# A graph-convolution kernel: first chunks of the next batch built inside the mix, a rearranged start, and eight sums of batch 0 formed on TensorE

### What does this kernel compute?

```python
# x (8, 2048, 64), adj (8, 2048, 2048), U (2048, 16), all float32
Ws = 0.5 * (adj + jnp.swapaxes(adj, -1, -2))
A = jax.nn.sigmoid(U @ U.T)
K = Ws * A[None, :, :]
deg = jnp.maximum(K.sum(axis=-1), 1e-12)
d = jax.lax.rsqrt(deg)
K = K * d[:, :, None] * d[:, None, :]
x = layernorm(x + w_scale * jnp.einsum('bnm,bmc->bnc', K, x))
support = jnp.einsum('bnf,fo->bno', x, weight)
x = layernorm(x + jnp.einsum('bmn,bmo->bno', adj, support) + bias)
```

### What was edited?

Three things are changed. (1) In batches 1 to 7 the first four chunks (adds, gates and multiplies) and the first two pieces of the spread before them move from the window to the end of the mix; VectorE does those chunks between its two calls of `norm0`; four next rows are loaded earlier, in between the second load of this batch, and the spread's order takes row 0 before row 8. (2) At the start, batch 0's rows are loaded square by square (the triangle that the chunks need first), the first chunks' sums are formed while U is split and turned, the copies of U's turned stacks go by halves on both engines, and the small constants are loaded later, by SyncE's queue. (3) In batch 0, the sum of a chunk in `ON_TENSOR` is formed in PSUM by a matmul of the chunk with the identity, on which the transposed blocks are accumulated; ScalarE writes its gate to SBUF, and VectorE only multiplies.

```diff
...
 EARLY = 4
+IN_MIX = 2
 LEAD = 8
 
 
-BEHIND = (2, 2, 1, 2, 1, 2, 1, 2, 1, 1, 2, 1, 1, 1)
+BEHIND = (2, 2, 2, 2, 2, 1, 1, 2, 2, 1, 1, 0)
 BY_ONES = 2
-CLEAR_AT = 1
+FIRST = 4
+IN_TURN = 3
+SUMS_AHEAD = 7
+ON_TENSOR = (10, 13, 16, 19, 22, 25, 28, 34)
 KT = 8
...
             ("rows", 0, [0, 1, 2, 3, 15]),
             ("rows", 1, [0]),
             diagonals(8),
+            ("turn_y",),
             ("rows", 1, [1]),
-            turn((3, 2), (2, 3), (3, 3)), ("turn_y",),
+            turn((3, 2), (2, 3), (3, 3)),
             ("rows", 1, [12, 2]),
             turn((2, 4), (3, 4), (2, 5)),
             ("rows", 1, [13, 3]),
@@ -97,19 +102,23 @@
             turn((2, 7), (3, 7), (3, 8)),
             ("rows", 1, [5, 6]),
             turn((3, 9), (3, 10), (3, 11)),
-            ("rows", 1, [7, 8, 9, 10, 11, 15])]
+            ("rows", 1, [7]), ("piece", 0), ("rows", 1, [8]), ("piece", 1),
+            ("build", [0, 1, 2], [0, 1]),
+            ("rows", 1, [9, 10]),
+            ("build", [3], [2, 3]),
+            ("rows", 1, [11, 15])]
 
 
 def chunk_groups(chunks):
 
-    return [[0]] + [list(range(c, c + 3)) for c in range(1, len(chunks), 3)]
...
 def window_plan(T, chunks):
 
-    n = LEAD
+    n = IN_MIX + LEAD
     groups = chunk_groups(chunks)
-    plan = [("piece", 0), ("piece", 1), ("turn", 0)] + [("piece", k) for k in range(2, n)]
+    plan = [("piece", IN_MIX), ("turn", 0)] + [("piece", k) for k in range(IN_MIX + 1, n)]
...
-    spread_order = list(range(EARLY, T)) + list(range(EARLY))
+    spread_order = list(range(EARLY, HALF)) + [0] + list(range(HALF, T)) + list(range(1, EARLY))
+    next_order = [row for row in spread_order if row >= EARLY]
...
+        return sum(1 for k in range(c + 1) if k not in ON_TENSOR) if b == 0 else BY_HAND + NCH * (b - 1) + c + 1
...
         turn_banks = [ps_t[:, 0, :], ps_t[:, 1, :], ps_c[:, :]]
-        gate_banks = [ps_a[:, 0, :], ps_a[:, 1, :], ps_v[:, :]]
-
-        def by_tile(ps):
-
-            return ps[:, :, :].rearrange("p b n -> p (b n)").bitcast(BF16).rearrange("q (t p) -> q p t", t=T)
+
+        def gate_bank(c):
+
+            if c < FIRST:
+                return (ps_a[:, 0, :], ps_v[:, :])[c % 2]
+            return (ps_a[:, 0, :], ps_a[:, 1, :], ps_v[:, :])[(c - FIRST) % 3]
...
+                if not last:
+                    load_next(b, t, par, 0)
                 sp.wait_ge(y_ready, PHASES * b + PHASES)
-                for row in range(HALF, T):
-                    load_again(b, par, row, HALF, CHUNK * (row // CHUNK + 1))
+                for k, row in enumerate(range(HALF, T, 2)):
+                    for near in (row, row + 1):
+                        load_again(b, par, near, HALF, CHUNK * (near // CHUNK + 1))
+                    if not last and k < IN_TURN:
+                        load_next(b, t, par, 1 + k)
...
-                sp.wait_ge(row_used, T * b + n + 1)
-                load_row(b + 1, t + par, 1 - par, spread_order[n])
+                row = next_order[n]
...
             sp.dma_start(u_in, u.rearrange("(p t) r -> p t r", p=P)).then_inc(u_in_done, 16)
-            for row in range(T):
-                load_row(0, 0, 0, row)
+            for g in range(G):
+                for row in range(CHUNK * g):
+                    sp.dma_start(rows[:, row, g * CW:(g + 1) * CW],
+                                 adj_rows[0, row][:, g * CW:(g + 1) * CW]).then_inc(square_in[g], 16)
+                for row in range(CHUNK * g, CHUNK * g + CHUNK):
+                    load_again(0, 0, row, 0, CHUNK * (g + 1))
+            sp.wait_ge(weight_zero, 1)
+            for q in range(2):
+                half = slice(C * q, C * q + C)
+                sp.dma_start(weight2[half, half], weight).then_inc(const_in, 16)
+            sp.dma_start(bias_b[:, 0, :], bias.partition_broadcast(P)).then_inc(const_in, 16)
+            sp.dma_start(scale_b[:, :], w_scale.partition_broadcast(P)).then_inc(const_in, 16)
             sp.dma_start(xs[:, 0], x_tiles[0]).then_inc(x_in[0], 16)
...
+                if b == 0 and j % CHUNK == 0 and j and g == 0:
+                    pe.wait_ge(square_in[j // CHUNK], 16 * j)
                 if first_of_row[j] == c:
                     pe.wait_ge(adj_in[place(j, par)], loads(j, b, t, 1))
-                if c >= 3:
-                    pe.wait_ge(sum_done, NCH * b + c - 2)
+                summed = b == 0 and c in ON_TENSOR
+                if b == 0 and c - 3 in ON_TENSOR:
+                    pe.wait_ge(k_done, c - 2)
+                elif c >= 3:
+                    pe.wait_ge(sum_done, sums_by(b, c - 3))
+                elif b > 0:
+                    pe.wait_ge(kt_done, NU * (b - 1) + done_by[NE - 3 + c])
+                if summed:
+                    pe.matmul(bank[:, 0:w], ident[:, :], rows[:, place(j, par), g * CW:g * CW + w],
+                              start=True, stop=False, skip_group_check=True)
                 for k, i in enumerate(blocks):
-                    last = pe.transpose(bank[:, k * P:(k + 1) * P],
-                                        rows[:, place(i, par), j * P:(j + 1) * P], ident[:, :])
+                    turned, block = bank[:, k * P:(k + 1) * P], rows[:, place(i, par), j * P:(j + 1) * P]
+                    if summed:
+                        last = pe.matmul(turned, block, ident[:, :], start=False, stop=True, skip_group_check=True)
+                    else:
+                        last = pe.transpose(turned, block, ident[:, :])
...
                 j, g, blocks = chunks[c]
                 w = P * len(blocks)
-                if c >= 3:
+                if c in (2, 3, 4):
+                    pe.wait_ge(k_done, NCH * b + c - 1)
+                elif c >= 6:
                     pe.wait_ge(k_done, NCH * b + c - 2)
-                elif b > 0:
-                    if c < 2:
+                if b > 0:
+                    if c == 0:
+                        pe.wait_ge(y_out, PHASES * (b - 1) + 1)
+                    elif c == 1:
+                        pe.wait_ge(n0_step, N0_STEPS * PHASES * (b - 1) + Y_READ)
+                    elif c == 5:
                         pe.wait_ge(y_out, PHASES * b)
-                    else:
+                    elif c == 6:
                         pe.wait_ge(n0_step, N0_STEPS * (PHASES * b - 1) + Y_READ)
-                pe.matmul(gate_banks[c % 3][:, 0:w], u_left[:, j * P:(j + 1) * P], u_right[:, g * CW:g * CW + w],
+                pe.matmul(gate_bank(c)[:, 0:w], u_left[:, j * P:(j + 1) * P], u_right[:, g * CW:g * CW + w],
...
                     elif step[0] == "turn_y":
                         turn_y(b, 0)
+                    elif step[0] == "piece":
+                        piece(b, b // 2, par, step[1])
+                    elif step[0] == "build":
+                        if b < B - 1:
+                            for c in step[1]:
+                                build_chunk(b + 1, b // 2 + par, 1 - par, c)
+                            for c in step[2]:
+                                gate_chunk(b + 1, c)
...
                 else:
                     pe.wait_ge(n0_step, N0_STEPS * (PHASES * b + phase - 1) + Y_READ)
+                    if b < B - 1:
+                        pe.wait_ge(k_done, NCH * (b + 1) + FIRST)
...
-            pe.wait_ge(const_set, 4)
+            def turn_stack(e, ps):
+                for half in range(2):
+                    for tt in range(T // 2):
+                        last = pe.transpose(ps[:, half, :].bitcast(BF16)[:, tt * P:(tt + 1) * P],
+                                            u_stack[:, e, half * T // 2 + tt].rearrange("p s r -> p (s r)"), ident_b[:, :])
+                    last.then_inc(u_turned, 1)
+
+            pe.wait_ge(ident_1, 1)
+            for c in range(3):
+                build_chunk(0, 0, 0, c)
+            pe.wait_ge(const_set, 3)
...
-            for e, ps in enumerate((ps_a, ps_t)):
-                target = ps[:, :, :].rearrange("p b n -> p (b n)").bitcast(BF16)
-                if e == 1:
-                    pe.wait_ge(u_split, 5 + 3)
-                for tt in range(T):
-                    last = pe.transpose(target[:, tt * P:(tt + 1) * P],
-                                        u_stack[:, e, tt].rearrange("p s r -> p (s r)"), ident_b[:, :])
-                last.then_inc(u_turned, 1)
-            pe.wait_ge(u_ready, 2)
-            pe.wait_ge(ident_1, 1)
-            for c in range(0, NCH, 2):
-                for k in (c, c + 1):
-                    build_chunk(0, 0, 0, k)
-                for k in (c, c + 1):
-                    gate_chunk(0, k)
+            turn_stack(0, ps_o)
+            for c in range(3, 5):
+                build_chunk(0, 0, 0, c)
+            pe.wait_ge(u_split, 5 + 3)
+            turn_stack(1, ps_a)
+            for c in range(5, SUMS_AHEAD):
+                build_chunk(0, 0, 0, c)
+            pe.wait_ge(u_ready, 4)
+            for c in range(SUMS_AHEAD):
+                gate_chunk(0, c)
+            for group in chunk_groups(chunks)[1:]:
```

(168 more changed lines are left out.)

4 lines of the change are left out of this document (1 added, 3 removed).

### Where does the old version spend its time?

The page is one execution under the profiler, slowest core; times in us unless marked ns, Lnnn a source line. Parts: engine busy times, 40 slices in busy tenths (PEclk is TensorE's granted clock), DMA queues, the critical chain, the costliest instruction groups (busy, mean ns, idle before and its releaser), DMA issues.

```text
span 935.8 us, 13580 instructions
## 1 busy us (share of the span) xinstructions
PE 857.8 (92%) x4794; PEld 415.2 (44%) x4832; DVE 584.0 (62%) x1633; ACT 328.6 (35%) x678; POOL 240.4 (26%) x230
## 2 busy tenths in 40 slices
PE   4669989999899989999899998999989998999994
PEld 3434435443444534545354543545345453454531
DVE  4970379653795348853697437965379644886325
ACT  4433234341443423334243433433244341433400
POOL 1830038000570006500183003800057000750000
PEclk8999999999999999999999999999999999999997
DMA  8942797459954698457983679645895459840751
GB/s 342 404 184 70 284 414 242 175 164 339 368 170 180 181 399 303 152 193 243 410 299 96 227 281 419 241 160 197 310 381 186 180 171 386 323 155 8 236 229 23
DMA packets 79780, 227.59 MB, mean 243 GB/s; under 512 B 38624, under 2 KB 38752, under 8 KB 63328
## 3 DMA queue, kind: packets, MB, share of 16 engines
q1 hardware_dynamic: 79264, 226.65, 65.9%
q10 hardware_dynamic: 448, 0.07, 0.0%
HBM read 222.50 MB, written 4.19 MB: 242 GB/s over the span
## 4 chain that ended last, share of the span: by engine, by line
PE 72%; DMA 17%; DVE 8%; issue 2%; SPq 1%; DVEq 0%
PE ps_a L464 25%; DMA rows<-in_adj 17%; PE ps_o L512 17%; PE ps_t L447 9%; PE ps_t L392 6%; PE ps_c L447 4%; PE ps_a L407 2%; PE ps_c L392 2%; PE ps_v L407 2%; PE ps_o L524 2%; PE ps_c L421 1%; DVE rows L721 1%; PE ps_v L498 1%; PE ps_c L416 1%; DVE rows L713 1%
## 5 line engine op out<-in xcount | busy, mean ns | idle before, releaser
L371 POOL TENSOR_TENSOR shared<-shared,rows 128x512 f32<-128x512 f32 (+2 forms) x224 | 239.7, 1070 | 592.1 <-ACT shared L657 512.1
L512 PE MATMUL ps_o<-rows,xs 128*64 128x512 f32 x1024 | 251.6, 614 | 16.5 <-DVE xs L786 15.5
L605 ACT ACTIVATE ps_a<-ps_a 128x512 f32<-128x512 f32 (+3 forms) x216 | 115.1, 533 | 282.4 <-PE ps_a L407 219.6
L464 PE MATMUL ps_a<-rows,shared 128*64 128x512 f32 x640 | 179.5, 604 | 2.9 <-DVE shared L754 2.9
L713 DVE TENSOR_TENSOR rows<-rows,ps_t 128x512 f32<-128x512 f32 (+3 forms) x216 | 133.6, 618 | 37.4 <-PE ps_t L392 36.1
L392 PE MATMUL ps_t<-ident,rows 128*128 128x128 f32 x760 | 128.5, 288 | 27.3 <-DMA rows<-in_adj 22.7
L392 PEld LDWEIGHTS ps_t<-ident,rows 128*128 128x128 f32 x760 | 86.0, 144 | 120.5 <-DVE rows L713 43.2
L721 DVE SCALAR_TENSOR_TENSOR rows<-rows,ps_a 128x512 f32<-128x512 f32 (+3 forms) x216 | 133.4, 617 | 3.5 <-ACT ps_a L605 1.1
L777 DVE TENSOR_TENSOR square<-ps_v,d_out 128x512 f32<-128x512 f32 x16 | 11.1, 691 | 189.9 <-PE ps_v L498 189.9
L512 PEld LDWEIGHTS ps_o<-rows,xs 128*64 128x64 f32 x1024 | 63.9, 137 | 134.6 <-issue 117.5
L447 PEld LDWEIGHTS ps_t<-ident,rows 128*128 128x128 f32 x640 | 69.1, 141 | 63.1 <-issue 56.6
(11 more groups left out here) (90 smaller groups left out, 697.7 us busy)
## 6 DMA issues: line engine op xcount, KB each, us to landing
rows<-in_adj SPq DMA_DIRECT2D x128, 1024.0 KB, 10.4
rows<-in_adj SPq DMA_DIRECT2D x128, 512.0 KB, 7.8
rows<-in_adj SPq DMA_DIRECT2D x64, 256.0 KB, 7.5
xs<-in_x SPq DMA_DIRECT2D x8, 512.0 KB, 6.9
out<-xs SPq DMA_DIRECT2D x7, 512.0 KB, 3.8
out<-xs SPq DMA_DIRECT2D x2, 256.0 KB, 2.6
rows<-in_L_gnn_U SPq DMA_DIRECT2D x1, 128.0 KB, 2.1
weight<-in_L_gnn_weight ACTq DMA_DIRECT2D x2, 16.0 KB, 4.6
```

The source lines that it names most:

```text
L371: pool.tensor_tensor(acc, acc, rows[:, place(j, par), g * CW:g * CW + w], ALU.add).then_inc(acc_step, 1)
L464: last = pe.matmul(ps_a[C * half:C * half + C, phase, :], z[:, i], moving, start=first, stop=True, skip_group_check=True)
L512: last = pe.matmul(ps_o[C * q:C * q + C, h, :], xs[:, par, m, :], rows[:, place(m, par), g * CW:(g + 1) * CW], start=(m == spread_order[0] ...
L605: act.activation(gate_banks[c % 3][:, 0:w], gate_banks[c % 3][:, 0:w], ACT.Sigmoid).then_inc(gate_done, 1)
```

### What were the times without the change?

| | before |
|---|---|
| median of 3 runs | 937.29 us (935.94 to 937.37) |
| the profiled execution | 937.61 us, span 935.8 us |
| mean granted TensorE clock | 0.978 |
| PE busy | 857.8 us (92%) |
| DVE busy | 584.0 us (62%) |
| ACT busy | 328.6 us (35%) |
| POOL busy | 240.4 us (26%) |
| DMA | 227.59 MB, mean 243 GB/s |

### Did it help?

New time over old: 1.0806, so slower.

| | before | after |
|---|---|---|
| median | 936.62 us (4 runs, 935.63 to 937.37) | 1012.32 us (4 runs, 1009.5 to 1014.09) |
| ratio, 95% interval | | 1.0806 (1.0773 to 1.0839) |
| mean granted TensorE clock | 0.978 | 0.969 |
| PE / DVE busy | 857.8 / 584.0 us | 880.3 / 592.8 us |
| first product of batch 0's mix | 66.78 us | 69.11 us |

What follows compares the result with a forecast made beforehand. VectorE was taken to bound the start, TensorE batch 1 onward, with its waiting the part to win. Start 9 us and batches 1 to 7 18 us gave 937 - 9 - 18 = 910; likeliest 912 us, range 900 to 925.

Steps and rivals of the forecast that it cites:

- The norm's waits: Batches 1 to 7, TensorE's seven waits of 2.2 us for the second norm0: 13 of 15.5 us would go.
- The rows' waits: Batches 1 to 7, TensorE's waits for adjacency rows outside the start: 5 of about 19 us won by earlier loads.
- The way to the other side that I named: Mix: TensorE waits for VectorE's norms 4.5 us a batch, losing 31 us, time about 941 us; chance of slower 0.03.
- The start: Batch 0's build, bound by VectorE: the changes there together give 9 us.
- Eight adds: Start: eight adds leave VectorE at 0.61 us each, winning 4.9 us.
- charged 1 us for all eight: Start, TensorE: eight identity matmuls, each at most the cost of four transposes, cost 1 us against the gain.
- the gap of 5 us: Start: first adds fill VectorE's 5.02 us wait for U's turned stack; with the halved u_right copy, about 3 us.
- the early waits: Start: square loads take away most of the early waits for rows, about 2 us.

### Why was the prediction wrong?

**The outcome and its cause.** The kernel went from 936.6 to 1012.3 us, since TensorE waits 97.3 us for rows of the adjacency, where it waited 23.1. In a window the spread of this batch (adj times x, two pieces for each row of tiles) runs among the chunks of the next batch's build, and a row of the next batch goes to the place of one that the spread has used up; the change put row 0 before row 8 in the spread, so the places of rows 8 to 15 come free two pieces later, and moved four chunks out of the window, so the new rows are needed sooner. TensorE's work between release and need fell to 3.4 to 4.5 us for rows 8 to 15 (4.4 to 10.2 before); a load of 1 MB takes 4.7 to 5.0 us with an empty queue. Behind the waits TensorE's clock was at its lower level in part, and what it then does late sets the next rows free late. With row 0 last again and nothing else, the kernel took 972.2 us; with four chunks out of the mix besides, 947.2 us; the order alone, put into the kernel before, cost 146 us (1082.5 us); and the changed kernel with two pieces moved ahead among the chunks, the order as changed, took 976.5 us. So the order is 40 of the 76 us, the chunks in the mix 25, and 11 are left for the start, the two pieces in the mix and the queue; the shares are those of this order of undoing.

Not all of the 74 us of new waits come from that slack. In the window looked at, rows 5 to 8 take 8.5 of 12.7 us, and their loads stood behind second loads of the batch that is being spread, 7.3 to 12.6 us from issue until TensorE went on. With row 0 last the waits for rows 5 to 7 were gone and a wait of 4.3 us for the second norm stood there instead; row 8's wait stayed at 3.9 us, and went once the four chunks were out of the mix besides.

**The norm's waits: the number right, the reason half.** I said that 13 of the 15.5 us in which TensorE waits for the second norm would go, since four chunks and two pieces leave the stretch before that wait and more of TensorE's work stands ahead of it. All went. But the first part of the reason works the other way: with chunks and pieces moved and row 0 last, that wait is 4.3 us a batch, 30.0 us in all, and with the pieces alone moved 3.4 us a batch, 23.7 us in all, from 2.2 us a batch. Only row 0, which lets ten pieces run before that norm where it was eight, took it away; and TensorE, not held there, then waited for rows 5 to 7 instead. The wait changed its name more than it was won.

**The rows' waits: the step that failed.** I wrote that rows 4 to 7 are asked for earlier, that the chunks also need them earlier, and took 5 of 19 us as won. I looked at when loads are asked for at the window's beginning, and not at when each place comes free against when its row is needed. The diff had both: the new order, and the new deal of pieces behind groups of chunks. Measured, the waits for rows grew by 74 us instead of falling by 5. The clock behind waits had no term in the sum either.

**The way to the other side that I named: not the one.** I feared that TensorE would wait in the mix for VectorE's norms. No such wait is among its waits. What VectorE's chunks in the mix did cost showed elsewhere: the second norm takes 8.6 us from its first operation to its last, 7.7 before and 7.7 with the chunks put behind it, and TensorE has less work ahead of the rows.

**The start: 9 us forecast, 2.3 us lost.** I took VectorE to be the bound from its first add on. It was so only from 30 us: of the 16 us from 14 to 30 it was busy 11.4. Eight adds did leave VectorE, but a summed chunk keeps its PSUM bank until the multiply and costs TensorE 1.4 us more. I had charged 1 us for all eight, with an identity matmul at most what four transposes cost; it takes 0.96 us to the next start, four transposes 0.44, and the four blocks as matmuls 0.45 us more than as transposes: eight times 1.4, or 11 us of TensorE's time. So each round of three chunks took 4.3 to 4.5 us, for 3.4 to 3.6 before, and VectorE waited about 1.5 us in it. Without these sums the first product came at 67.16 us, against 69.1 to 70.5 in five runs with them and 66.78 before. So they cost 2 to 3 us, and the rest of the new start won nothing: with the sums left out the first chunk of row 12 was added at 41.85 us, at 41.92 before, because it needs 13 of the 16 MB, for which TensorE then waited 5.25 us. My terms for the gap of 5 us and for the early waits were real, and lay before a point that the DMA sets.

**Left open.** What the last 11 us over before are is not settled: in the run with order and chunks put back, the first product came 3.7 us later than before, and the norm's waits were 23.7 us for 15.5, but neither was tried alone.

### What carries over to other kernels?

Where a buffer is refilled behind its last reader, write down for each part the work between release and need, and compare the smallest with one whole load as the trace has it, and with what stands before that load in the queue; an order that only moves two independent pieces forward changes that sum for everything behind them. A wait that goes away is won only if the next one does not grow: look at what the engine meets next. Moving work out of a stretch that loads hide behind shortens what hides them. And before an engine is relieved in a loading phase, find the first moment at which the DMA must have brought the bulk: what is won ahead of it is not won.

### What did the runs show of the hardware?

- The granted clock fell to 0.50 behind waits of 2 to 4 us of TensorE, and the eight matmuls after took 3.7 us for 1.9. Not every such wait did it: in the kernel before, a wait of 2.21 us for the norm was followed by eight matmuls in 3.53 us (at 120.85 us, clock 0.50), one of 2.20 us by eight in 1.94 us (at 231.18). The order put alone into the kernel before had a mean of 0.925, from 0.978, and 58 us more of TensorE's busy time with the same instructions: waits cost more than they last. The Trainium skill ("TensorE: Matmul & The Clock Gate", "What's actually happening") tells of the same two levels, 1.2 and 2.4 GHz; the trace agrees, with 0.50 and 1.00.
- A 128x128 float32 block as a matmul with the identity takes twice a transpose: two records and 0.89 us for four, against one record each and 0.44 us.
- GpSimd's adds of 128x128 to 128x384 (three in 3.19 us from 241.50 us) fell on VectorE's second norm, and its square of 128x512 with both inputs in SBUF took 1.37 us there, 0.69 us where GpSimd was idle: before the change, and with the chunks put behind the norm. Two other VectorE operations that read only SBUF and overlap the same adds (at 241.20 and 243.14 us) took 0.69 us. The Trainium skill ("SBUF — State Buffer", "SBUF: two separate sides") says that a VectorE operation with two SBUF inputs and a GpSimd operation that reads SBUF lock each other out of a shared port pair; the square's doubled time fits that, the other two do not show it, and no run here isolated it.
